# A transformer block on eight cores: a root, a subtraction and one weight part in other places of their engines' orders, and x's first half on another DMA queue

### What is the reference?

```python
ada = silu(c) @ W_ada + b_ada                      # c: one vector of 288 per sequence
shift_msa, scale_msa, gate_msa, shift_mlp, scale_mlp, gate_mlp = split(ada, 6)
h = layernorm(x) * (1 + scale_msa) + shift_msa     # x: 64 x 64 x 288, float32
x = x + gate_msa * attention(h, W_qkv, b_qkv, W_proj, b_proj)   # 16 heads of 18
h = layernorm(x) * (1 + scale_mlp) + shift_mlp
x = x + gate_mlp * (gelu(h @ W_fc1 + b_fc1) @ W_fc2 + b_fc2)    # 288 -> 1152 -> 288
```

### Which lines change?

Five lines move. On GpSimd the root of x's second half goes behind the first two low parts, with a wait for that root's end ahead of the third. The load of x's first half leaves SyncE's queue, where it was first, and becomes the first of ScalarE's, ahead of cond; the early conditioning weights are now SyncE's first. On ScalarE `exp(3, 0)` goes ahead of `fc2_hi(1)`. On VectorE `less_max(3, 1)` goes ahead of the variance and root of tiles 1 and 0.

```diff
         @block.sync
-            load_x(0)
             sp.dma_start(wada_early[0:KADA], w_early).then_inc(s_early, 16)
...
             load_qk(0)
-            load_x(1)
+            sp.dma_start(x_sb[:, TH:NT, :], x[:, TH:NT, :]).then_inc(s_x[1], 16)
             load_qk(1)
...
         @block.gpsimd
-            roots(TH, TH, 2)
             lo(1, heads[A_LO], by_head(qk_raw[:, 0, :]), heads[A_HI], 1, 2)
             lo(2, heads[B_LO], by_head(qk_raw[:, 1, :]), heads[B_HI], 2, 2)
+            roots(TH, TH, 2)
+            pool.wait_ge(s_root, 2)
             lo(3, heads[R][LOW], by_head(qk_raw[LOW, 2, :]), heads[R][LOW], 3, 2)
...
         @block.scalar
+            act.dma_start(x_sb[:, 0:TH, :], x[:, 0:TH, :]).then_inc(s_x[0], 16)
             act.dma_start(cond_sb[:, :], cond).then_inc(s_cond, 16)
...
             take_pt(2, 1)
+            exp(3, 0)
             fc2_hi(1)
-            exp(3, 0)
             exp(3, 1)
...
         @block.vector
             add_attention(1)
+            less_max(3, 1)
             k = variance(1, 1, k)
             k = root(0, 1, 3, k)
-            less_max(3, 1)
             outputs(2)
```

More of the change, by code:

```diff
@@ L203, in _ @@
         def _(sp):
-            def load_x(g_):
-                part = slice(g_ * TH, (g_ + 1) * TH)
-                sp.dma_start(x_sb[:, part, :], x[:, part, :]).then_inc(s_x[g_], 16)
-            load_x(0)
             sp.dma_start(wada_early[0:KADA], w_early).then_inc(s_early, 16)
```

### Where does the old version spend its time?

How to read it: one execution, slowest core, us unless ns; L and a number is a source line. 1 busy time by engine, 2 the same in 40 slices (tenths; PEclk the granted TensorE clock), 3 DMA queues, 4 the chain that set the end, 5 groups by cost and what they waited for, 6 DMA issues and landing times.

```text
span 95.7 us, 2394 instructions; the slowest of 8 cores (94.1 to 95.7 us)
## 1 busy us (share of the span) xinstructions
PE 83.7 (87%) x935; PEld 73.0 (76%) x935; DVE 59.9 (63%) x158; ACT 54.0 (56%) x116; POOL 44.3 (46%) x63
## 2 busy tenths in 40 slices
PE   3987775999999999999965799999998999999930
PEld 1326465998599999889854579998897999999920
DVE  5757899609870640887986999399596536451430
ACT  1597371039469577699581979973830249960000
POOL 6920049708159910019869100799889960000000
PEclk9999997599999999999999999999999999999996
DMA  1979999999992198975980000000000000200212
GB/s 7 263 213 286 282 220 212 214 294 286 246 319 86 46 193 152 220 145 145 146 200 9 3 0 0 7 0 0 0 0 0 0 7 0 62 0 0 88 38 63
DMA packets 5679, 10.65 MB, mean 111 GB/s; under 512 B 534, under 2 KB 3870, under 8 KB 5572
## 3 DMA queue, kind: packets, MB, share of 16 engines
q1 hardware_dynamic: 5648, 10.49, 44.5%
q10 hardware_dynamic: 20, 0.02, 0.2%
HBM read 9.76 MB, written 0.74 MB: 110 GB/s over the span
## 4 chain that ended last, share of the span: by engine, by line
PE 56%; ACT 10%; DVE 9%; POOL 9%; DMA 7%; issue 4%; SPq 0%; DVEq 0%; ACTq 0%
PE ring L849 12%; PE ring L1004 10%; PE ring L842 8%; DMA ada_space<-in_w_early 7%; PE score L936 5%; POOL wfc L288 3%; PE ring L907 3%; PE pt L946 3%; PE pv L960 3%; POOL g_lo L309 2%; PE ring L980 2%; ACT probs_t L403 2%; POOL rstd L269 2%; ACT wfc L358 2%; PE ring L918 2%
## 5 line engine op out<-in xcount | busy, mean ns | idle before, releaser
L849 PE MATMUL ring<-tok,wqk 128*128 128x256 f32 (+1 forms) x98 | 15.0, 303 | 2.5 <-POOL wqk L288 1.8
L842 PE MATMUL ring<-tok,wfc 128*128 128x256 f32 (+1 forms) x126 | 16.8, 288 | 0.2 <-ACT g L429 0.2
L842 PEld LDWEIGHTS ring<-tok,wfc 128*128 128x128 f32 (+1 forms) x126 | 15.6, 189 | 0.9 <-ACT g L429 0.6
L849 PEld LDWEIGHTS ring<-tok,wqk 128*128 128x128 f32 (+1 forms) x98 | 13.6, 206 | 3.1 <-POOL wqk L288 2.0
L288 POOL TENSOR_TENSOR wfc<-fc_raw,wfc 128x288 fp32r<-128x288 f32 (+1 forms) x12 | 9.5, 822 | 12.2 <-ACT wfc L365 8.8
L1004 PE MATMUL ring<-wfc,g_hi 128*128 128x288 f32 x72 | 14.6, 298 | 0.0
L1004 PEld LDWEIGHTS ring<-wfc,g_hi 128*128 128x128 f32 x72 | 11.5, 189 | 0.0
L1004 PE MATMUL ring<-wfc,g_lo 128*128 128x288 f32 x36 | 10.7, 296 | 0.0
L309 POOL TENSOR_TENSOR g_lo<-g,g_hi 128x256 fp32r<-128x256 f32 x9 | 7.0, 784 | 7.6 <-ACT g_hi L433 7.6
L429 ACT ACTIVATE g<-ring 128x256 f32<-128x256 f32 x18 | 6.9, 382 | 5.8 <-PE ring L842 3.1
L383 ACT ACTIVATE qkt<-ring 128x512 f32<-128x512 f32 x7 | 4.0, 594 | 7.9 <-PE ring L849 7.9
(11 more groups left out here) (122 smaller groups left out, 163.2 us busy)
## 6 DMA issues: line engine op xcount, KB each, us to landing
ada_space<-ada_scratch SPq DMA_DIRECT2D x8, 288.0 KB, 7.1
ada_space<-in_w_late SPq DMA_DIRECT2D x1, 1296.0 KB, 16.1
raw<-in_w_fc SPq DMA_DIRECT2D x3, 432.0 KB, 10.6
fc_raw<-in_w_fc SPq DMA_DIRECT2D x2, 576.0 KB, 18.1
ada_space<-in_w_early SPq DMA_DIRECT2D x1, 648.0 KB, 6.5
x_sb<-in_x SPq DMA_DIRECT2D x2, 288.0 KB, 6.2
raw<-in_w_qk SPq DMA_DIRECT2D x2, 288.0 KB, 8.0
out<-x SPq DMA_DIRECT2D x8, 72.0 KB, 1.7
```

The lines of the kernel that those rows point to most:

```text
L842: return mm(to[0:count, 0:HT], w[rows, of_w, channels], tok[rows, of_tok, half(g_)], start=k == 0, stop=k == len(PASSES) - 1)
L849: return mm(to[:, kind * HT:(kind + 1) * HT], wqk[rows, of_w, at:at + P], tok[rows, of_tok, half(g_)], start=start, stop=stop)
```

### How long did it take before?

| what | value |
|---|---|
| time, median of 3 runs | 97.78 us (97.58 to 98.38) |
| the profiled execution's own time | 97.52 us |
| its span, slowest core (core 1) | 95.7 us; all cores 94.1 to 95.7 us |
| mean granted TensorE clock, core by core | 0.98, 0.974, 0.979, 0.995, 0.993, 0.972, 0.974, 1.0 |
| busy: PE, DVE, ACT, POOL | 83.7, 59.9, 54.0, 44.3 us |
| chain that ended last, by engine | PE 56%, ACT 10%, DVE 9%, POOL 9%, DMA 7% |
| cond in, SiLU starts on ScalarE | 3.69 us |
| x's first half in, VectorE's statistics start | 4.75 us |
| early weights in, PE starts on them | 7.84 us |
| ScalarE rounds the first q-and-k weights | 9.37 us, for 0.67 us |

### Did it help?

The edit cost 6.1% of the run time.

The changed kernel took 104.3 us (median of 5; 103.8 to 107.6) against 97.87 us for the kernel before on the same chip; the ratio is 1.061, 95% interval 1.056 to 1.066.

The account below looks back on a forecast made before the run. The kernel was taken as bound by TensorE's fixed order, with gaps where it waits. 97.8 - 1.5 (root's move) + 0.3 (load's move) - 0.1 (end of attention) = 96.5 us, between 95.2 and 98.0.

Parts of the forecast that it names:

- the load's move: Start of the kernel: the first product starts 0.6 to 1.3 us later, of which only about 0.3 us is new.
- The root's move: First q-and-k product: TensorE's 1.75 us wait for the first low part goes; at most 2.8 us, gain capped at 1.5.
- the size of the delay on the queues: Load queues at the start: cond, due at 3.69 us, stands behind x's first half and comes 1 to 1.7 us later.
- The prediction's own path to slower: Cond over 2 us late, conditioning chain and first product follow, idle TensorE's clock falls: 98.8 us; slower had chance 0.12.
- that little of the delay would be new: First product: of its 0.6 to 1.3 us later start only about 0.3 us counts, the root's cap being there already.
- the cap by the root: First product: TensorE waits for x's normalised second half until about 19.4 us, 20.9 before, which caps the gain at 1.5 us.
- The end of attention: Subtraction of 0.69 us leaves the path between root and outputs, root waits for a weight part 0.6 us later: 0.1 us gained.

### Why was the prediction wrong: it priced the load's move at 0.3 us, and it costs 7.5?

The kernel was predicted to go from 97.8 to 96.5 us; it went to 104.3 us, outside the range of 95.2 to 98.0 us. The main cause is the move of x's first half from the head of SyncE's DMA queue to ScalarE's. With that load put back and everything else of the change kept, the kernel took 96.6 to 97.0 us; the move alone, in the kernel before, made 105.8 us.

**The root's move was read rightly.** It was to take away TensorE's 1.75 us wait for the first low weight part and the low clock behind it, and to be capped near 1.5 us by the root of x's second half, which slips. The root's move alone gave 96.4 us, ratio 0.982 (0.973 to 0.991), with the second, third and fourth pass at 0.88 us per six matmuls on nearly every core, no wait for the low part, and a wait of 0.64 us for x's normalised second half in its place.

**The step that failed is the size of the delay on the queues.** The prediction saw that cond, the small load with the conditioning vector, now stood behind x, and put cond 1 to 1.7 us later. It came 3.6 to 5.5 us later, core against the same core before: at 6.8 to 9.2 us instead of 3.2 to 3.7. It also let the lateness of x itself count for nothing. VectorE began on x at 6.9 to 8.4 us, where before it had begun at 4.4 to 4.8 us, on seven cores straight behind its own earlier work, so that x had landed sooner still. The estimate let x share the DMA engines with the early weights without asking how. From 3 to 5 us the two queues moved as many packets (62 of ScalarE's, 61 of SyncE's on the slowest core), but a packet of the early weights is three times as large as one of x, so x got 0.14 MB and SyncE's loads 0.42 MB; and SyncE's next weights followed.

Three runs show the cause. With cond and the bias rows issued ahead of x on ScalarE's queue, cond was in at 3.6 to 4.3 us but x only at 8.1 to 11.6, and the kernel took 106.3 us: to mend the order in the small queue does not help. With x on SyncE's queue but second, behind the early weights, cond was in at 3.2 to 4.4 us, x came at 6.6 to 8.2, the first product started 2.2 to 5.1 us later than before, and the one undisturbed execution took 101.5 us: x behind the early weights is dear with cond in time, partly because TensorE then began the product at its lower clock. And with x and cond on ScalarE's queue as in the change, but SyncE held until x had landed, x was in 2.8 to 3.0 us after its issue and cond at 3.7 to 3.9 us, and the kernel took 99.8 us. It is the traffic at the same time that costs, not the queue's own pace.

**The prediction's own path to slower had the mechanism, with a chance of 0.12, and not the size.** It said: cond more than 2 us late, the whole conditioning chain and the first product behind it, 98.8 us. That chain came, and it grew. On the slowest core, against the same core before, cond was 3.95 us late, the eight filler matmuls behind it took 3.59 us instead of 2.88 and the product of the early weights 1.51 instead of 0.87, and the first product started 5.46 us late (16.53 against 11.07). The profile shows the granted clock at 1.00 there, so the lower clock that the prediction named is not shown for these rows.

The Trainium skill, page "DMA: Bandwidth & Descriptors", section "Issuing engines are not separate DMA queues", says that DMAs from the scalar and sync engines end up on the same 16 DMA engines and interleave there; by that rule a load taken from the head of the only busy queue does not get a lane of its own but loses its turn. The trace agrees: 2.96 us for x with none of SyncE's loads beside it, about 6 us and more with them. The section "Queues, rings and completion order" of the same page says that each DMA engine takes the queues in turns, packet by packet. The trace agrees for the first loads of the changed kernel, 62 packets against 61; but with x issued last on ScalarE's queue, at 1.92 us, its packets began to move only at about 5 to 6.7 us, and what held them back is open.

**A second step failed with it: that little of the delay would be new.** The prediction held that the cap by the root was there already, so that a later start of the first product would hide behind it. But VectorE takes the statistics of x's second half only after it has modulated the first, so the root moves with the start: on the slowest core it ran at 18.50 us, where 14.2 had been counted on. Nothing hid. Of the delay of 3.3 to 6.1 us at the first product, core against the same core before, the removed wait gave back a part, and attention's scores started 1.2 to 4.2 us later than before on the eight cores.

**The rest of the 6% came further on and was not foreseen.** On four cores TensorE paused 0.75 to 2.12 us in the middle of the same group of matmuls, near 43 us, with no releaser in the profile. In the slowest core its granted clock was then 0.67 from 45 to 50 us. The kernel before never shows the pause, nor does the one with the load put back. The four in which SyncE's early weights go ahead of x or beside it show it on four to eight cores (0.2 to 2.1 us); two other cores, one with the root's move alone and one with SyncE held, paused 0.17 and 0.33 us in a later group. On all of these 25 cores TensorE went on 1.3 to 1.65 us after a 16 KB packet of the profile's instruction queue had landed. At the common matmul that packet had landed at most 1.1 us before the matmul was due on the 23 cores with the pause, and at least 1.2 us before it on all others. This points at instructions that arrive late and not at data; why the packet came late (38.5 to 43.4 us in the changed kernel, 34.4 to 38.8 before) is open, and no run took the pause away by itself. Since the metric is the slowest of eight cores, it counts: the cores without the pause ended at 96.7 to 99.5 us, those with it at 100.8 to 102.5. Core 3, whose first product started at 17.22 us, did not pause and ended at 98.5; core 7 started it at 16.53, paused 2.12 us and ended at 102.5.

**The end of attention had the wrong sign.** Two reorders there, an exponential ahead of a weight part on ScalarE and a subtraction ahead of variance and root on VectorE, were to gain 0.1 us. The steps that the prediction named came: the root went 0.5 us later, and the last transposes of the probabilities came 2 us sooner. What it left out is TensorE's idle time, which now lay in two pieces of 1.39 and 1.14 us, behind which the granted clock was 0.51 to 0.74 over 4 us on seven of eight cores. With all three reorders the kernel took 96.6 to 97.0 us, with the root's move alone 95.7 to 96.6: a cost of about 0.5 us, from two undisturbed executions on one side and hardly clear of the spread.

### What carries over to other kernels?

A second DMA queue is not a second road: the load that the critical chain needs first belongs at the head, with nothing large in flight beside it. A small load needed early did well at the head of its own queue (in at 3.2 to 4.4 us, with the early weights in flight on the other queue) and badly behind a large load that was itself slowed (6.8 to 9.2 us). Price such a move by what the other queue will have in flight until the load lands, and in which packet sizes, not by the two loads' own sizes. And when a cap is used to hide a delay, check that the cap doesn't itself start from what is delayed.

### What did the runs show of the hardware that was not expected?

- A load of 288 KB took 2.8 to 3.0 us from issue to landing over the eight cores with no weight load beside it. Beside SyncE's weight loads VectorE could begin on it 6.2 to 7.6 us after issue when it was issued at 0.73 us and 6.2 to 9.7 us when issued at 1.92 us, with a spread of up to 3.5 us between cores of one execution.
- A 9 KB load right behind that one on the same queue was usable within about 0.2 us of it when the other queue was empty (3.87 against 3.69).
- Two busy queues moved packets one for one (62 and 61 from 3 to 5 us), and so shared the bytes by packet size: 0.14 MB in packets of 2304 bytes, 0.42 MB in packets of mostly 6912.
- TensorE can stand up to 2.12 us inside a group of like matmuls with no wait shown, at the same instruction on several cores and not on others; on 25 cores it went on 1.3 to 1.65 us after a 16 KB packet of the instruction queue had landed.
- Work given to TensorE sooner can cost time: idle time in two pieces of 1.39 and 1.14 us was followed by a granted clock of 0.51 to 0.74 over 4 us on seven cores, where waits of 0.67 and 1.25 us in the same part of the kernel had left it at 1.00. An eighth core, with 1.37 and 1.13 us, kept 1.00, so these lengths do not settle it by themselves.
